# Four layers on one core: the second scan's states in PSUM, its softplus split over the first scan, an earlier slot fill and idle TensorE products

**Profiler page.** One profiled execution on the slowest core, in us unless ns is written; L12 is line 12 of the kernel. 1 busy time (PEld: TensorE's weight loads), 2 busy tenths in 40 slices (PEclk: granted clock), 3 DMA queues, 4 the chain that ended last, 5 costly groups with the idle time before them and its releaser, 6 DMA issues.

```text
span 945.4 us, 12499 instructions
## 1 busy us (share of the span) xinstructions
PE 808.8 (86%) x4194; PEld 522.4 (55%) x4194; DVE 672.5 (71%) x1014; ACT 440.3 (47%) x826; POOL 431.2 (46%) x297
## 2 busy tenths in 40 slices
PE   7977898937999999894698979999996978979992
PEld 3322233335878877683586445555565866646661
DVE  4889999889999999997565656777867374322222
ACT  5753332360767766672554805665544412113331
POOL 3026666411489988883299102426511431613331
PEclk9887888867999999997799968999998986979997
DMA  6112121754122222120200211332126010261114
GB/s 228 51 67 89 67 67 67 311 204 136 45 90 89 90 89 89 59 76 1 84 1 1 74 50 57 102 118 78 53 77 216 1 67 1 78 196 45 45 45 161
DMA packets 28916, 81.84 MB, mean 87 GB/s; under 512 B 3424, under 2 KB 17648, under 8 KB 27472
## 3 DMA queue, kind: packets, MB, share of 16 engines
q1 hardware_dynamic: 26464, 73.38, 22.7%
q0 software_dynamic: 2256, 6.18, 1.8%
q10 hardware_dynamic: 144, 1.57, 0.4%
HBM read 65.77 MB, written 17.35 MB: 88 GB/s over the span
## 4 chain that ended last, share of the span: by engine, by line
PE 44%; DVE 34%; issue 9%; POOL 5%; ACT 3%; DMA 3%; DVEq 1%; SPq 0%; POOLq 0%; ACTq 0%
DVE M L656 7%; DVE M L646 6%; PE ps L514 6%; PE ps L1385 5%; PE ps L1760 5%; PE ps L1764 4%; PE ps L505 3%; PE ps L1802 3%; PE ps L938 3%; DVE F L877 2%; POOL ZT L1021 2%; PE ps L1404 2%; DVE stats L299 2%; POOL slot_scratch L1270 2%; PE ps L1671 1%
## 5 line engine op out<-in xcount | busy, mean ns | idle before, releaser
L792 PE MATMUL ps<-W,ZT 128*128 128x256 f32 x512 | 120.9, 379 | 0.0
L592 POOL TENSOR_TENSOR M<-M 128x1024 f32<-128x1024 f32 x32 | 75.3, 2354 | 86.6 <-DVE M L466 47.4
L672 POOL TENSOR_TENSOR M<-N,M 128x1024 f32<-128x1024 f32 x32 | 82.0, 2562 | 58.0 <-DMA M<-dbl_scratch 43.2
L1831 ACT ACTIVATE N<-ps 128x512 f32<-128x512 f32 x128 | 69.5, 595 | 77.6 <-PE ps L1764 77.6
L792 PEld LDWEIGHTS ps<-W,ZT 128*128 128x128 f32 x512 | 92.5, 190 | 10.0
L679 POOL TENSOR_TENSOR W<-W,M 128x1024 f32<-128x1024 f32 x32 | 84.5, 2641 | 7.2 <-DVE M L656 7.2
L1852 DVE TENSOR_REDUCE W<-ps 128x4 f32<-128x1024 f32 x64 | 78.1, 1221 | 11.5 <-PE ps L1764 8.2
L1760 PE MATMUL ps<-M,W 32*128 32x256 f32 x512 | 76.8, 433 | 10.9 <-DVE W L1858 5.7
L1764 PE MATMUL ps<-W,M 32*128 32x256 f32 x512 | 82.0, 414 | 0.0
L514 PE MATMUL ps<-M,ident 128*128 128x512 f32 x128 | 73.9, 731 | 7.3 <-DVE M L617 7.3
L608 DVE TENSOR_TENSOR_SCAN M<-ps,M 128x1024 f32<-128x1024 f32 x32 | 73.3, 2291 | 9.2 <-ACT ps L561 6.4
(11 more groups left out here) (292 smaller groups left out, 1706.2 us busy)
## 6 DMA issues: line engine op xcount, KB each, us to landing
M<-dbl_scratch SPq DMA_DIRECT2D x48, 512.0 KB, 3.7
W<-in_gu SPq DMA_DIRECT2D x1, 4800.0 KB, 15.8
W<-in_gu SPq DMA_DIRECT2D x1, 4352.0 KB, 13.9
slot_scratch<-in_slots SPq DMA_DIRECT2D x1, 3999.0 KB, 18.2
att_scratch<-W SPq DMA_DIRECT2D x28, 128.0 KB
M<-slot_scratch SPq DMA_DIRECT2D x3, 1032.0 KB, 9.8
W<-in_gu SPq DMA_DIRECT2D x2, 1536.0 KB, 6.9
W<-in_dn SPq DMA_DIRECT2D x1, 2176.0 KB, 18.7
```

Source lines behind the costliest of these rows:

```text
L592: nc.gpsimd.tensor_tensor(dBu[:, t, :], du[0][:, t, :], Bb[:, par, :], ALU.mult).then_inc(S("dBu_rdy"), 1)
L672: nc.gpsimd.tensor_tensor(dBu[:, t, :], du[1][:, t, :], Bb[:, par, :], ALU.mult).then_inc(S("dBu1_rdy"), 1)
L792: last = nc.tensor.matmul(ps[:, UBANK[j % 2], e * DIM:(e + 1) * DIM], ZT[:, c, t * P:(t + 1) * P], gu[:, c, 2 * j + e, :], start=(c == 0), ...
```

**Starting point.**

| what | value |
|---|---|
| time, median of 3 (lowest to highest) | 952.48 us (946.63 to 953.77) |
| time of the profiled execution | 947.92 us |
| span in its profile | 945.4 us |
| TensorE busy | 808.8 us, 86% |
| VectorE busy | 672.5 us, 71% |
| ScalarE busy | 440.3 us, 47% |
| GpSimd busy | 431.2 us, 46% |
| chain that ended last, by engine | TensorE 44%, VectorE 34%, issue 9%, GpSimd 5% |
| the two largest lines of that chain | L656 7%, L646 6% (weighing and scan of the second layer) |
| granted TensorE clock, mean | 0.904 of full |

**Task.**

```python
x = x + tanh(g_xattn[0]) * ssm0(ctx_1024, layernorm(x))
x = x + tanh(g_ffn[0])   * mixture0(layernorm(x))      # 16 experts, top 4, and a shared one
x = x + tanh(g_xattn[1]) * ssm1(ctx_1024, layernorm(x))
x = x + tanh(g_ffn[1])   * ternary(layernorm(x))
# then attention, a wide layer, attention, and a mixture of 16 experts, top 2

def ssm(h, z, ...):
    u = silu(conv(in_proj_w @ h) + conv_b)
    dt_low, B, C = split(x_proj_w @ u)
    delta = softplus(dt_proj_w @ dt_low + dt_b)
    for each position l:
        state = state * exp(delta[l] * -exp(A_log)) + (delta[l] * u[l]) * B[l]
        y[l] = sum over the 16 states of state * C[l]
    return (y + D * u) * silu(z)
```

**Patch.** The states of a piece of the second scan are written to PSUM bank 7 in place of SBUF; the weighing product reads them there, follows in the same step, behind the experts' two products, and the next scan waits for it. The transposes of the mixture keep one bank (6) of two. The second layer's softplus is cut into pieces: absolute value, exponential and the affine step go to ScalarE during states 10 to 12 of the first scan (whose loop is unrolled there), the small-argument polynomial to GpSimd behind its last drive of the first scan, the logarithm to ScalarE behind the first gate, and what is left stays on VectorE, partly ahead of and within the first tail. The scratch rows of the last mixture are filled (4 MB) at the start of the first scan, and the first two rows of B of the second layer are loaded right after the first scan's last drive. TensorE gets idle products (identity by 512 columns, results unused) at eight places.

```diff
-UBANK, TBANK, YBANK = (4, 5), (6, 7), (2, 3)
+UBANK, TBANK, YBANK, HBANK = (4, 5), 6, (2, 3), 7
...
+        log1 = two(W[:, w_free:w_free + 2 * TOK])
...
+        def stay_busy(bank, n):
+
+            for _ in range(n):
+                nc.tensor.matmul(ps[:, bank, :], ident[:], ctxT[:, 0:HALF], start=True, stop=True)
...
+            sp.dma_start(moe[:, 0:MOE_COLS - 32], a["moe"]).then_inc(S("ld_w3"), 16)
+            sp.dma_start(slot_dram, a["slots"]).then_inc(S("ld_w3"), 16)
...
+        def row1(n):
+            return dbl_dram[1][n, :].rearrange("(o n) -> o n", o=1).to_broadcast([P, TOK])
+
+        def mamba1_first_rows(sp):
             sp.wait_ge(S("dbl_out"), 32)
             sp.wait_ge(S("dBu_rdy"), 2 * NSTATE)
             for par in range(2):
-                load_rows(sp, 1, par, par)
+                sp.dma_start(Bb[:, par, :], row1(par)).then_inc(S("b1_in"), 16)
+
+        def mamba1_sync(sp):
+            for par in range(2):
+                sp.dma_start(Cb[:, par, :], row1(par + NSTATE)).then_inc(S(f"bc{par}"), 16)
...
+        def softplus1_exponent(act, step):
+
+            for t in range(2):
+                if step == 0:
+                    nc.scalar.activation(Cb[:, t, :], delta[1][:, t, :], ACT.Abs).then_inc(S("sp_exp"), 1)
+                elif step == 1:
+                    act.wait_ge(S("sp_exp"), 6 + t + 1)
+                    nc.scalar.activation(log1[:, t, :], Cb[:, t, :], ACT.Exp, scale=-1.0).then_inc(S("sp_exp"), 1)
                 else:
-                    ins.then_inc(S("du_done"), 1)
-            dve.wait_ge(S("a_done"), l + 1)
+                    act.wait_ge(S("sp_exp"), 8 + t + 1)
+                    nc.scalar.activation(du[1][:, t, :], log1[:, t, :], ACT.Identity, scale=1.0 / 3.0,
+                                         bias=col("mhalf")[:, 0:1]).then_inc(S("sp_exp"), 1)
+
+        def softplus1_logarithm(act):
+            for t in range(2):
+                act.wait_ge(S("sp_poly"), t + 1)
+                nc.scalar.activation(log1[:, t, :], log1[:, t, :], ACT.Ln, bias=1.0).then_inc(S("sp_ln"), 1)
+
+        def softplus1_gpsimd(pool, link):
+
+            for t in range(2):
+                e, q = log1[:, t, :], du[1][:, t, :]
+                pool.wait_ge(S("sp_exp"), 10 + t + 1)
+                link(nc.gpsimd.tensor_scalar(Cb[:, t, :], e, 2.0 ** -7, None, ALU.is_lt))
+                link(nc.gpsimd.tensor_tensor(q, q, e, ALU.mult))
+                link(nc.gpsimd.tensor_scalar(q, q, 1.0, None, ALU.add))
+                nc.gpsimd.tensor_tensor(q, q, e, ALU.mult).then_inc(S("sp_poly"), 1)
+
+        def softplus1_delta(dve, link, t):
+            d, log = delta[1][:, t, :], log1[:, t, :]
+            dve.wait_ge(S("sp_ln"), 2 + t + 1)
+            link(nc.vector.copy_predicated(log, Cb[:, t, :].bitcast(mybir.dt.uint32), du[1][:, t, :]))
+            link(nc.vector.scalar_tensor_tensor(d, d, 0.0, log, ALU.max, ALU.add))
+
+        def softplus1_drive(dve, link, t):
+            link(nc.vector.tensor_tensor(du[1][:, t, :], delta[1][:, t, :], u[1][:, t, :], ALU.mult))
+
+        def softplus1_skip(dve, t):
+            nc.vector.tensor_scalar(u[1][:, t, :], u[1][:, t, :], col("D1")[:, t:t + 1], None,
+                                    ALU.mult).then_inc(S("du_done"), 1)
+
+        def softplus1_rest(dve):
+            dve.wait_ge(S("a_done"), 2)
             nc.vector.tensor_scalar(Aneg, Aneg, -1.0, None, ALU.mult).then_inc(S("delta_done"), 1)
-
-            if l == 0:
-                dve.wait_ge(S("u_done"), 3)
-                nc.vector.memset(dAp.rearrange("p (b l) -> p b l", b=BATCH)[:, :, 0:1], 0.0).then_inc(S("delta_done"), 1)
-            else:
-                dve.wait_ge(S("scores"), 1)
-                nc.vector.memset(dAp1.rearrange("p (b l) -> p b l", b=BATCH)[:, :, 0:1], 0.0).then_inc(S("delta_done"), 1)
-            dve.wait_ge(S("delta_done"), 2 * (l + 1))
+            dve.wait_ge(S("scores"), 1)
+            nc.vector.memset(dAp1.rearrange("p (b l) -> p b l", b=BATCH)[:, :, 0:1], 0.0).then_inc(S("delta_done"), 1)
+            dve.wait_ge(S("delta_done"), 4)
...
-            decays(0, True)
-            with act.Fori(1, NSTATE) as n:
-                decays(n, False)
+            for n in range(NSTATE):
+                decays(n, n == 0)
+                if 10 <= n < 13:
+                    softplus1_exponent(act, n - 10)
...
+            if l == 0:
+                nc.scalar.activation(Aneg, col("alog1").rearrange("p (t n) -> p t n", t=2), ACT.Exp).then_inc(S("a_done"), 1)
...
+            softplus1_delta(dve, link, 0)
...
-            if not (isinstance(g, int) and g < 4):
-                dve.wait_ge(S("hC1_rdy"), g - 3)
-            nc.vector.tensor_tensor_scan(hst[:, t, at], dAp1[:, at], dBu[:, t, at], 0.0,
+            if not (isinstance(g, int) and g < 1):
+                dve.wait_ge(S("hC1_rdy"), g)
+            nc.vector.tensor_tensor_scan(ps[:, HBANK, :], dAp1[:, at], dBu[:, t, at], 0.0,
                                          ALU.mult, ALU.add).then_inc(S("h1_rdy"), 1)
...
-                dve.wait_ge(S(f"bc{par}"), 8 * NSTATE + 32 + tile * 32)
+                dve.wait_ge(S(f"bc{par}"), 8 * NSTATE + 16 + tile * 32)
                 if not (isinstance(g, int) and g < 4):
                     dve.wait_ge(S("y1_acc"), tile * 4 + 2 * par + t - 1)
             dve.wait_ge(S("h1_rdy"), g + 1)
-            nc.vector.tensor_tensor(hC[:, t, at], hst[:, t, at], Cb[:, par, at], ALU.mult).then_inc(S("hC1_rdy"), 1)
+            nc.vector.tensor_tensor(hC[:, t, at], ps[:, HBANK, :], Cb[:, par, at], ALU.mult).then_inc(S("hC1_rdy"), 1)
...
-            if t == 0:
-                pool.wait_ge(S(f"bc{par}"), 8 * NSTATE + 32 + tile * 32)
+            if isinstance(tile, int) and tile == 0:
+                pool.wait_ge(S("b1_in"), 32)
+            elif t == 0:
+                pool.wait_ge(S(f"bc{par}"), 8 * NSTATE + 16 + tile * 32)
             if not (isinstance(tile, int) and tile == 0 and par == 0):
                 pool.wait_ge(S("h1_rdy"), (tile * 4 + k - 1) * 2)
+            else:
+                pool.wait_ge(S("du_done"), 3 + t)
             nc.gpsimd.tensor_tensor(dBu[:, t, :], du[1][:, t, :], Bb[:, par, :], ALU.mult).then_inc(S("dBu1_rdy"), 1)
...
+            if l == 0:
+                softplus1_drive(dve, link, 0)
...
-                if begun(t, j, 2):
-                    pe.wait_ge(S("hT_done"), g - 1)
+                if begun(t, j, 1):
+                    pe.wait_ge(S("hT_done"), g)
                 else:
                     pe.wait_ge(S("xs_done"), NT)
                 for e in range(2):
-                    last = nc.tensor.transpose(ps[:, TBANK[j % 2], e * P:(e + 1) * P],
+                    last = nc.tensor.transpose(ps[:, TBANK, e * P:(e + 1) * P],
...
                 for j in range(PAIRS):
                     mamba1_scan(dve, t, j)
-                    if begun(t, j, 1):
-                        mamba1_weigh(dve, *ago(t, j, 1))
                     hidden(t, j)
+                    mamba1_weigh(dve, t, j)
                     if j == 2 and begun(t, j, PAIRS):
                         update(t - 1, 1 - par)
 
-            def tail(t):
-                mamba1_weigh(dve, t, PAIRS - 1)
-                update(t, 1)
-
-            tiles(dve, body, tail)
+            dve.wait_ge(S("xs_done"), NT)
+            tiles(dve, body, lambda t: update(t, 1))
...
+            stay_busy(0, 5)
             turn_rows(0)
...
+            mamba1_first_rows(sp)
             sp.wait_ge(S("xm_done"), BATCH)
             sp.dma_start(tern, tern_dram).then_inc(S("tern_in"), 16)
-            sp.dma_start(moe[:, 0:MOE_COLS - 32], a["moe"]).then_inc(S("ld_w3"), 16)
-            sp.dma_start(slot_dram, a["slots"]).then_inc(S("ld_w3"), 16)
+            sp.wait_ge(S("du_done"), 4)
             mamba1_sync(sp)
...
-            act.wait_ge(S("yg_done"), 2)
-            act.wait_ge(S("y_tr"), BATCH)
-            softplus_scalar(act, 1)
+            softplus1_logarithm(act)
...
             mamba0_gpsimd(pool)
+            softplus1_gpsimd(pool, link)
             ln_gpsimd(pool, link, 1)
-            pool.wait_ge(S("du_done"), 4)
             mixture_gpsimd(pool)
...
             mamba0_tensor(pe)
+            stay_busy(6, 5)
             mamba_tail_tensor(pe, 0)
+            stay_busy(3, 4)
             ln_tensor(pe, 1, 0)
+            stay_busy(3, 2)
             pe.wait_ge(S("ld_w0"), 80)
             router_tensor(pe, 0)
             shared0_tensor(pe)
             mixture_tensor(pe)
             pe.wait_ge(S("x_done"), NT)
+            stay_busy(2, 13)
             mamba_tail_tensor(pe, 1)
+            stay_busy(3, 4)
             pe.wait_ge(S("xm_done"), 2 * BATCH)
             ternary_tensor(pe)
+            stay_busy(7, 2)
             pe.wait_ge(S("w1_rdy"), 6)
             ln_tensor(pe, 3, 1)
...
+            stay_busy(1, 3)
             ln_tensor(pe, 7, 5)
...
-            softplus_vector(dve, link, 1)
+            softplus1_skip(dve, 0)
```

(63 more changed lines are left out.)

**Forecast.** The prediction took VectorE to bound the first expert mixture, with TensorE the next floor. Its terms summed as 952.5 - 10 - 7 - 2 + 1 = 934.5 us, with 925 to 945 us in 8 cases of 10.

**Effect.** Faster: a run takes 2.9% less time than it did.

The changed kernel takes 922.29 us (921.04 to 923.20, 4 runs) against 949.56 us for the kernel before (945.84 to 953.77, now 4 runs). The ratio is 0.9711, interval 0.9659 to 0.9762: faster by 27.3 us, where 18 were forecast, and 2.7 us under the forecast range. The profiled execution took 922.5 us, its span is 920.6 us.

The account below looks back on a forecast made before the run.

Parts of the forecast that it names:

- the length of the product: Second scan's weighing product: 1094 ns with operands and result in SBUF, 685 ns for the same size with one operand in PSUM.
- TensorE as the next floor: First expert mixture: VectorE binds it, TensorE close behind at 2.86 us a step, against 3.04 us in the earlier stretch.
- the 26 us of VectorE's time: First expert mixture: 64 shorter weighing products free 64 x 0.41 = 26 us of VectorE, not all reaching the end.
- Mixture, 10 forecast: First expert mixture with the second scan inside: 0.15 us gained in each of 64 steps, counted as 10 us.
- Stretch ahead of the mixture, 7 forecast: First tail to router: softplus work leaves VectorE or moves into its waits, idle products may raise TensorE's clock; 7 us gained.
- hoped for the clock here: Router ahead of the mixture: it waits for TensorE at clock 0.54, which idle products may raise; within the 7 us.
- Clock elsewhere, 2 forecast: Other low places of TensorE's clock, the last experts' start among them: 2 us more gained.
- Side costs, 1 us forecast: Reordered DMAs and the ScalarE pieces in the first scan: about 1 us lost.
- The way to the other side: First scan delayed by ScalarE pieces and early slot fill, second scan longer, idle products ahead of needed ones: 958 us.

**Why the change brought 27 us and the forecast said 18.**

**The main cause.** The kernel fell from 949.56 to 922.29 us, and in the traces the largest part, 12.7 of 24.8 us, came from the second scan's states in PSUM. The product that weighs the states (128 by 512) took 1094 ns on average with both operands in SBUF, beside GpSimd's products on SBUF, and 683 ns with the states in PSUM. With this part alone the kernel took 936.85 us against 946.22, and the mixture 192.4 us in place of 205.0, as long as with the whole change. With the states in SBUF and everything else as changed it took 941.47 us and the mixture 212.2, so the new order of VectorE's work does not make the gain; the states in PSUM with the old order were not run. The forecast had the length of the product right (685 ns) and the part that would bring the most. The second large part is the softplus split over the first scan: put back whole it cost 9.8 us by medians, as much as the 9.4 us that the PSUM part alone brought.

**What the long product really cost.** The forecast took the mixture as bound by VectorE, with a product of 1.09 us in every step, and TensorE as the next floor. The trace of the kernel before says otherwise. In 49 of 63 steps TensorE's products already came back after its own 2.81 us, with a weighing product of 0.93 us in most steps. The loss, 11.8 us in all, lay nearly all in six steps of 3.6 to 5.0 us, where the product took 2.1 to 2.9 us; five of the six began within 0.1 us behind the start of a GpSimd product on SBUF. With the states in PSUM no product took over 686 ns and all these steps were gone. So of the 26 us of VectorE's time that the shorter mean frees, most was worth nothing, and the few longest products were worth nearly all.

The Trainium skill says in "SBUF — State Buffer", section "Who interferes with whom", that a VectorE instruction with two SBUF inputs contends with a GpSimd instruction that reads SBUF, and one with at most one SBUF input does not. The trace agrees: the product took 0.67 us ahead of GpSimd's work, 1.15 us beside it and 2.86 us right behind the start of a GpSimd product, 916 ns on average with GpSimd's sums of the states cut to four columns, and 683 ns with one input in PSUM.

**The step that failed: the sizes of the sum's terms.** The forecast counted 10 us for the mixture, 7 for the stretch ahead of the router, 2 for the clock elsewhere, and took 1 off for side costs.

- Mixture, 10 forecast, 12.7 measured. This is the largest miss. The forecast read 3.04 us a step before and 2.86 us for the floor, both from products counted in windows, and then counted 0.15 us a step, less than the 0.18 between its own two readings. The scans start 2.98 us apart before and 2.80 after, on average over 63 steps. Both readings were 0.06 us high, their difference was right, and it makes 11.5 us. The other 1.1 us came behind the last scan, which the forecast did not count. That TensorE is the floor is shown: with half of each scan piece left out, 34 us of VectorE's work, the mixture stayed at 192.1 us and the time at 921.4.
- Stretch ahead of the mixture, 7 forecast. The traces show 6.5 us, and that this is near is in part luck, since it is the sum of two larger things. From the first tail's transposes to the second scan it is 10.3 us less (45.6 to 35.2 us), and with the softplus put back alone the kernel took 9.8 us more (929.77 against 919.95 on one chip). Against this the first tail began 3.8 us later than before, which the forecast did not see (2.3 us in a second trace of the changed kernel): the polynomial on GpSimd ran at the end of the first scan, delayed the logarithm (VectorE waited 2.3 us) and stretched one of VectorE's SBUF products from 1.2 to 1.9 us, and 2.6 us of the softplus now stand ahead of the tail. The forecast also hoped for the clock here. The router's products did fall from 7.0 to 4.4 us, but with all idle products out this stretch was as short (35.4 us).
- Clock elsewhere, 2 forecast, 4.1 in the traces: 2.0 us around the second tail, and 2.1 at the last experts, counted from the landing of the rows that they wait for (112.6 to 110.5 us to the end). At the experts' start TensorE ran at a granted clock of 0.50 before and 1.00 after, and the first two expert tiles' first products took 1.45 us in place of 2.71. Without idle products these two stretches were 1.0 to 2.1 and 1.9 to 2.4 us longer. By medians the idle products alone brought 3.6 us (ratio 0.9925, interval 0.9885 to 0.9965), and the five at the experts alone 0.45 us, which the spread of the runs does not resolve. So about 3 to 4 of the 27 us are theirs.
- Side costs, 1 us forecast: none was found where they were looked for, in the first scan. The slot fill moved ahead is rather a small gain; put back, the time rose by 4.7 us, of which the trace gives the loads about 2.6.

The forecast sum started from 952.5 us; with a fourth run of the kernel before its median is 949.6, which is 2.9 of the 12.2 us between forecast and result. Of the remaining 9.3 us (27.3 less 18) the traces give 6.8 (24.8 less 18): 2.7 mixture, 2.1 clock, 1 side costs, less 0.5 ahead of the mixture, and 1.4 us between the ternary layer and the landing of the last experts' rows, where two traces of the changed kernel differ by more than that. The rest is the step from the spans, which differ by 24.8 us, to the medians, which differ by 27.3. The range was too narrow at its lower end for terms that had been taken at their cautious value.

**The way to the other side**, 958 us by a delayed first scan, a longer second scan and idle products in the way, did not come about. The scan that writes PSUM takes 1230 ns against 1216. The pieces of softplus on ScalarE fitted into the first scan, whose last piece starts at 182.0 us against 182.6. Some idle products do stand in the way: without the two ahead of the router its scores came 1.8 us earlier in the trace, with no difference that the medians resolve, and the five ahead of the experts held their first tile for 1.3 us, less than they gave back.

**What the runs found beyond the change.** With the polynomial spread over the first scan between GpSimd's drives (the products that feed the scan), its exponentials and logarithm moved ahead, and the first drives of the second scan held back, the kernel took 916.56 us, ratio 0.9654 (0.9617 to 0.9692) to the kernel before; the change itself had 0.9711. The tail's transposes then start at 195.1 us in place of 198.7. Holding the drives alone gave nothing (920.77 us): VectorE's product was short again, 1.2 in place of 3.2 us, but VectorE then waited 3.3 us in place of 1.35 for the router's scores.

**What to carry to other kernels.**

Where VectorE and GpSimd both read SBUF, look at the spread of one product's durations, not at its mean: here it was 0.67 us alone, 0.93 us in most steps and up to 2.86 us right behind the start of a GpSimd product. Then put one of its inputs in PSUM, or move GpSimd's work under instructions that have one there. Take the floor of the next engine from the distance of equal groups in the trace (2.81 us), not from whole steps in a window (2.86), and add up what the single distances have over it: that sum was 11.8 us before the change, and the mixture gained 12.7. Idle TensorE products paid here only in a wait that ended with real work at the low clock; ahead of work that was ready they delayed it.

**What the runs showed of the hardware that was not expected.**

- GpSimd and VectorE hold each other up by whole microseconds: single VectorE products with both inputs in SBUF took 3.2 us in place of 1.2, and a router product of 0.3 us took 2.4 us (in the repeated run of the changed kernel) when GpSimd's 2.35 us product began 0.05 us ahead of it. VectorE's scans with one input in PSUM did not change beside GpSimd's products in SBUF: all 32 of the first scan took 2290 or 2291 ns.
- GpSimd's one-input operations on 128 by 1024 f32 (a comparison or an addition with a constant) took 2.78 us, more than its two-input product (2.35 us).
- The router's TensorE products took 7.0 us at a granted clock of 0.50, and 3.7 to 4.6 us at 0.78 to 1.00 with idle products before them.
